# An attention stage on TensorE's two 64-row halves: head by head, with the row sums divided out after it

## The diff under test

- The attention stage uses TensorE as two halves of 64 rows. q high, q low, k high and k low are each held twice in their own tiles: rows 0 to 47 serve one chunk of 384 queries, rows 64 to 111 another. A step is one 128-key tile against both chunks. Scores are three pairs of matmuls (k high by q high with the row of maxima, k high by q low, k low by q high). Before, both low parts and the product of the two lows were in four full-height matmuls; that last product is now left out.
- The products split the 128 keys into two halves. Each half multiplies its rows of e high and e low into the banks of both chunks, in two rounds that cross over, with a semaphore between the rounds. The weights are v high, ones, zeros and v low in 112 columns, so v is stored that wide in memory.
- The maxima take one pair of matmuls a unit (two query tiles, 384 keys) instead of two matmuls.
- ScalarE keeps one exponential of 768 columns and one rounded copy a step; `e_full` has 4 slots, `e_hi` and `e_lo` 7. VectorE and GpSimd each make one half of `e_lo` in every step.
- The maxima are turned by VectorE and go to q's row by eight transfers a third of a head. The output is taken out 112 rows by 768 columns, three times a head, stored by channel, and its low part is added in memory by a GpSimd transfer. The division moves to the projection stage, where the reciprocals are spread over channels by a matmul; that stage's transposes go.

```diff
+ONE, LOW = HD, 64
+VW = LOW + HD
...
-        v = sb("v", [P, 2, NT, HEADS, 2, HD])
+        v = sb("v", [P, 2, NT, HEADS, VW])
...
+            pool.memset(v[:], 0.0).then_inc(v_filled, 1)
+            pool.wait_ge(v_filled, 1)
+            pool.memset(v[:, :, :, :, ONE:ONE + 1], 1.0).then_inc(v_filled, 1)
...
+    PAIRS = NCH // 2
+    STEPS = PAIRS * KT
     LAG = 4
-    SLOTS = 6
-    UNITS = QT * (NCH // 2)
+    FULLS, SLOTS = 4, 7
     KB = 64
-    MAX_FROM = 12
+    HT = N // 2 // P
+    UNITS = HT * NCH
+    THIRD = UNITS // PAIRS
+    MAX_FROM = 28
     AHEAD = STEPS - MAX_FROM
+    TAKE_AT, ADD_AT = LAG, LAG + 5
+    assert UNITS == STEPS and THIRD < AHEAD
...
+    def unit_at(h, n):
+        g, u = (h + 1, n - MAX_FROM) if n >= MAX_FROM else (h, n + AHEAD)
+        return (g, u) if 0 <= g < NHEAD else None
+    def ended_at(h, n, late):
+        for at, whose in ((n - late, h), (n - late + STEPS, h - 1)):
+            if at > 0 and at % KT == 0 and at <= STEPS and 0 <= whose < NHEAD:
+                return whose * PAIRS + at // KT - 1
+        return None
...
+        e_full = sb("e_full", [P, FULLS, 2, CHUNK])
         e_hi = sb("e_hi", [P, SLOTS, 2, CHUNK], F32R)
         e_lo = sb("e_lo", [P, SLOTS, 2, CHUNK], F32R)
+        o_t = sb("o_t", [VW, 2, 2, CHUNK])
+        mx_part = sb("mx_part", [P, 2, 2, HT, NCH])
+        mx = sb("mx", [P, 2, 32], F32R)
+        mx_t = sb("mx_t", [P, 2, 32])
...
+            def row(g, j):
+                turn = g * PAIRS + j
+                sp.wait_ge(mx_turned, turn + 1)
+                at_least(sp, row_in, turn * 128)
+                for x in range(2):
+                    to = f32(q_hi[x * KB + HD:x * KB + HD + 1, g % 2, j * CHUNK:(j + 1) * CHUNK]).rearrange("o (t r n) -> o t r n", t=3, n=32)
+                    for r in range(4):
+                        sp.dma_start(to[:, :, r], mx_t[32 * r + 3 * x:32 * r + 3 * x + 3, turn % 2]).then_inc(row_in, 16)
+            def store(turn):
+                sp.wait_ge(o_out, turn + 1)
+                at_least(sp, stored, turn * 16)
+                at_least(sp, sum_stored, turn * 16)
+                sp.dma_start(result(turn), o_t[0:HD, turn % 2].rearrange("p x n -> p (x n)")).then_inc(stored, 16)
+                sp.dma_start(sums_v[turn // PAIRS, turn % PAIRS].unsqueeze(0),
+                             o_t[ONE:ONE + 1, turn % 2].rearrange("p x n -> p (x n)")).then_inc(sum_stored, 16)
...
+            def lo_of(h, n):
+                pool.wait_ge(e_hi_made, h * STEPS + n + 1)
+                at_least(pool, o_done, h * STEPS + n - SLOTS + 1)
+                e = slot(h, n)
+                pool.tensor_tensor(e_lo[:, e, 0], e_full[:, full(h, n), 0], f32(e_hi[:, e, 0]), ALU.subtract).then_inc(lo_pool, 1)
+            def add_low(turn):
+                pool.wait_ge(stored, (turn + 1) * 16)
+                at_least(pool, added, turn * 16)
+                pool.dma_start(result(turn), o_t[LOW:VW, turn % 2].rearrange("p x n -> p (x n)"), accum_op=ALU.add).then_inc(added, 16)
...
+            def exponentials(h, n):
+                step = h * STEPS + n
+                act.wait_ge(s_done, step + 1)
+                at_least(act, lo_dve, step - FULLS + 1)
+                at_least(act, lo_pool, step - FULLS + 1)
+                act.activation(e_full[:, full(h, n)], ps_s[:, n % 2, :, 0:CHUNK], ACT.Exp, scale=float(HD) ** -0.5).then_inc(e_made, 1)
+            def round_off(h, n):
+                step = h * STEPS + n
+                act.wait_ge(e_made, step + 1)
+                at_least(act, o_done, step - SLOTS + 1)
+                act.activation(e_hi[:, slot(h, n)], e_full[:, full(h, n)], ACT.Copy).then_inc(e_hi_made, 1)
+            def take_out(turn):
+                act.wait_ge(o_done, (turn + 1) * KT)
+                at_least(act, stored, (turn - 1) * 16)
+                at_least(act, sum_stored, (turn - 1) * 16)
+                at_least(act, added, (turn - 1) * 16)
+                act.activation(o_t[:, turn % 2], ps_o[0:VW, :, 0:CHUNK], ACT.Copy).then_inc(o_out, 1)
+            def body(h, main, prev):
                 for n in range(STEPS):
+                    if ended_at(h, n, TAKE_AT) is not None:
+                        take_out(ended_at(h, n, TAKE_AT))
                     if main:
+                        exponentials(h, n)
+                    if main and n:
+                        round_off(h, n - 1)
+                    if prev and n == 0:
+                        round_off(h - 1, STEPS - 1)
...
+            def lo_of(h, n):
                 dve.wait_ge(e_hi_made, h * STEPS + n + 1)
                 at_least(dve, o_done, h * STEPS + n - SLOTS + 1)
+                e = slot(h, n)
+                dve.tensor_tensor(e_lo[:, e, 1], e_full[:, full(h, n), 1], f32(e_hi[:, e, 1]), ALU.subtract).then_inc(lo_dve, 1)
+            def maxima(g, u):
+                i, piece = divmod(u, NCH)
+                number = g * UNITS + u
                 if u == 0:
+                    at_least(dve, mx_folded, (g - 1) * PAIRS)
+                dve.wait_ge(m_done, number + 1)
+                dve.tensor_reduce(mx_part[:, g % 2, :, i, piece:piece + 1], max_banks(number), AX.X, ALU.max).then_inc(m_free, 1)
+            def fold(g, j):
+                turn = g * PAIRS + j
+                dve.wait_ge(m_free, g * UNITS + (j + 1) * THIRD)
+                at_least(dve, mx_turned, turn - 1)
+                dve.tensor_reduce(mx[:, turn % 2, 0:6].rearrange("p (x t) -> p x t", x=2), mx_part[:, g % 2, :, 3 * j:3 * j + 3],
+                                  AX.X, ALU.max).then_inc(mx_folded, 1)
+            def turn_row(g, j):
+                turn = g * PAIRS + j
+                at_least(dve, row_in, (turn - 1) * 128)
+                dve.wait_ge(mx_folded, turn + 1)
+                dve.transpose(mx_t[:, turn % 2], f32(mx[:, turn % 2])).then_inc(mx_turned, 1)
+            def body(h, main, prev):
                 for n in range(STEPS):
+                    if prev and n < 2:
+                        lo_of(h - 1, n - 2 + STEPS)
+                    if main and n >= 2:
+                        lo_of(h, n - 2)
+                    unit = unit_at(h, n)
+                    if unit is not None and unit[1] % THIRD == 0 and unit[1]:
+                        turn_row(unit[0], unit[1] // THIRD - 1)
+                    if unit is not None and unit[1] == 0 and unit[0]:
+                        turn_row(unit[0] - 1, PAIRS - 1)
+                    if unit is None and n == MAX_FROM and h == NHEAD - 1:
+                        turn_row(h, PAIRS - 1)
                     if unit is not None:
                         maxima(*unit)
+                        if unit[1] % THIRD == THIRD - 1:
+                            fold(unit[0], unit[1] // THIRD)
...
+            def maxima(g, u):
+                i, piece = divmod(u, NCH)
+                number = g * UNITS + u
                 if u == 0:
+                    pe.wait_ge(q_k_hi_in, (g + 1) * 64)
+                at_least(pe, m_free, number - 2 if number < AHEAD else number)
+                bank = max_banks(number)
+                for x in range(2):
+                    last = pe.matmul(bank[:, x], q_hi[half(x), g % 2, i * P:(i + 1) * P],
+                                     k_hi[half(x), g % 2, piece * CHUNK:(piece + 1) * CHUNK], start=True, stop=True)
+                last.then_inc(m_done, 1)
+            def scores(h, n, part):
+                p, t = divmod(n, KT)
+                cols, keys = slice(p * CHUNK, (p + 1) * CHUNK), slice(t * P, (t + 1) * P)
+                if part == 0:
+                    if t == 0:
+                        pe.wait_ge(row_in, (h * PAIRS + p + 1) * 128)
+                    at_least(pe, e_made, h * STEPS + n - 1)
+                    if h == 0 and n < 2:
+                        pe.wait_ge(m_free, AHEAD)
+                if part == 1 and n == 0:
+                    pe.wait_ge(lo_in, (h + 1) * 64)
+                k, q, rows = ((k_hi, q_hi, HD + 1), (k_hi, q_lo, HD), (k_lo, q_hi, HD))[part]
+                for x in range(2):
+                    last = pe.matmul(ps_s[:, n % 2, x, 0:CHUNK], k[half(x, rows), h % 2, keys], q[half(x, rows), h % 2, cols],
+                                     start=part == 0, stop=part == 2)
+                if part == 2:
+                    last.then_inc(s_done, 1)
+            def products(h, n, turn):
+                p, t = divmod(n, KT)
+                crossed = (n + turn) % 2
+                if turn == 0:
+                    if n == 0:
+                        pe.wait_ge(v_in_sem, (h + 1) * 16)
+                    if t == 0:
+                        at_least(pe, o_out, h * PAIRS + p)
+                    pe.wait_ge(e_hi_made, h * STEPS + n + 1)
+                    pe.wait_ge(lo_dve, h * STEPS + n + 1)
+                    pe.wait_ge(lo_pool, h * STEPS + n + 1)
+                else:
+                    pe.wait_ge(o_half, h * STEPS + n + 1)
+                for part in (e_hi, e_lo):
```

(228 more changed lines are left out.)

278 lines of the change are left out of this document (79 added, 199 removed).

## The program it belongs to

```python
local = conv7x7_depthwise(x); local = batch_norm(local)
qkv = layernorm(x_flat) @ qkv_w.T + qkv_b          # (B, N, 3, 8, 48)
q = q + layernorm(local_flat)
attn = softmax(einsum('bhnd,bhmd->bhnm', q, k) * 48**-0.5, axis=-1)
out = einsum('bhnm,bhmd->bhnd', attn, v)
out = x_flat + out @ proj_w.T + proj_b
```

## The kernel as it stood

| | before |
|---|---|
| median of three runs | 5597.0 us |
| profiled execution, its own time | 5600.54 us |
| span of the profile | 5598.5 us |
| PE busy | 5360.9 us (96%), 31032 matmuls |
| PEld busy | 5108.0 us |
| DVE busy | 3769.9 us (67%) |
| ACT busy | 3923.0 us (70%) |
| POOL busy | 2099.7 us (38%) |
| granted TensorE clock, mean | 0.984 |

### One profiled run, no edit

One profiled execution on the slowest core, in us unless ns is written; L12 is line 12 of the kernel. 1 busy time (PEld: TensorE's weight loads), 2 busy tenths in 40 slices (PEclk: granted clock), 3 DMA queues, 4 the chain that ended last, 5 costly groups with the idle time before them and its releaser, 6 DMA issues. The chain is left out here.

```text
span 5598.5 us, 88334 instructions
## 1 busy us (share of the span) xinstructions
PE 5360.9 (96%) x31032; PEld 5108.0 (91%) x31032; DVE 3769.9 (67%) x5933; ACT 3923.0 (70%) x5629; POOL 2099.7 (38%) x1028
## 2 busy tenths in 40 slices
PE   8989979999999999999999999999897889999999
PEld 7879968999999999999999999999887888989898
DVE  4456667777777777777777777777554545655655
ACT  6755537888888888888888888888726754434353
POOL 0013325666666666666666666666400000000000
PEclk9999979999999999999999999999999999999999
DMA  4468852122131221312213131131185431111111
GB/s 131 129 182 274 268 168 48 31 46 41 31 56 31 48 39 31 56 31 50 37 31 56 31 51 36 31 56 31 38 272 144 126 75 30 52 35 47 39 39 47
DMA packets 516707, 419.22 MB, mean 75 GB/s; under 512 B 342896, under 2 KB 497200, under 8 KB 506672
## 3 DMA queue, kind: packets, MB, share of 16 engines
q1 hardware_dynamic: 488432, 379.21, 28.9%
q10 hardware_dynamic: 27840, 34.37, 1.8%
HBM read 252.72 MB, written 160.43 MB: 74 GB/s over the span
## 5 line engine op out<-in xcount | busy, mean ns | idle before, releaser
L845 POOL TENSOR_TENSOR a_e_lo<-a_e_full,a_e_hi 128x768 fp32r<-128x768 f32 x864 | 1939.7, 2245 | 1298.3 <-ACT a_e_hi L855 1298.3
L918 DVE TENSOR_REDUCE a_mx_part<-a_ps_m 128x2 f32<-128x768 f32 x1700 | 1628.5, 958 | 729.7 <-PE a_ps_m L980 716.6
L886 ACT ACTIVATE a_e_full<-a_ps_s 128x768 f32<-128x768 f32 x1728 | 1405.2, 813 | 467.3 <-PE a_ps_s L998 467.3
L855 ACT ACTIVATE a_e_hi<-a_e_full 128x768 fp32r<-128x768 f32 x1728 | 1450.3, 839 | 0.0
L998 PE MATMUL a_ps_s<-a_q,a_k_hi 113*128 113x384 f32 x3456 | 1170.0, 339 | 1.7 <-DVE a_mx_part L918 1.7
L998 PE MATMUL a_ps_s<-a_q,a_k_lo 113*128 113x384 f32 x3456 | 1167.1, 338 | 0.0
L1012 PE MATMUL a_ps_o<-a_e_hi,a_v 128*97 128x384 f32 x3456 | 916.0, 346 | 5.1 <-ACT a_o_t L861 3.8
L980 PE MATMUL a_ps_m<-a_k_hi,a_q 112*128 112x384 f32 x3400 | 881.2, 340 | 33.7 <-DMA a_q<-q_lo 28.5
L1012 PE MATMUL a_ps_o<-a_e_lo,a_v 128*97 128x384 f32 x3456 | 882.1, 336 | 0.0
L911 DVE TENSOR_TENSOR a_e_lo<-a_e_full,a_e_hi 128x768 fp32r<-128x768 f32 x864 | 831.8, 963 | 36.6 <-ACT a_e_hi L855 36.6
L998 PEld LDWEIGHTS a_ps_s<-a_q,a_k_hi 113*128 113x128 f32 x3456 | 649.6, 188 | 22.8 <-issue 2.2
(11 more groups left out here) (147 smaller groups left out, 7158.2 us busy)
## 6 DMA issues: line engine op xcount, KB each, us to landing
local<-c_res ACTq DMA_DIRECT2D x192, 168.0 KB, 2.3
v<-n_v SPq DMA_DIRECT2D x24, 1152.0 KB, 7.1
a_v<-v SPq DMA_DIRECT2D x32, 864.0 KB, 14.8
a_k_hi<-k_hi SPq DMA_DIRECT2D x63, 432.0 KB, 6.8
a_k_lo<-k_lo SPq DMA_DIRECT2D x63, 432.0 KB, 16.0
c_band_raw<-in_taps SPq DMA_DIRECT2D x768, 24.0 KB, 2.0
c_x_raw<-in_x_conv SPq DMA_DIRECT2D x96, 144.0 KB, 2.2
n_xc<-in_x_tok SPq DMA_DIRECT2D x24, 576.0 KB, 6.7
```

Of the source, the lines that this page charges most:

```text
L845: pool.tensor_tensor(e_lo[:, e], e_full[:, e], f32(e_hi[:, e]), ALU.subtract).then_inc(lo_pool, 1)
L855: act.activation(e_hi[:, slot(par, n)], e_full[:, slot(par, n)], ACT.Copy).then_inc(e_hi_made, 1)
L886: act.activation(e_full[:, slot(par, n)], ps_s[:, n % 2, :, 0:CHUNK], ACT.Exp, scale=float(HD) ** -0.5).then_inc(e_made, 1)
L918: dve.tensor_reduce(mx_part[:, par, t, 2 * pair:2 * pair + 2], max_bank(h, u), AX.X, ALU.max).then_inc(mx_red[u % 2], 1)
```

## Timing with the edit

The kernel needs nearly the same time, 0.35% less.

The changed kernel takes 5579.59 us (median of five runs, 5576.37 to 5588.83) against 5600.88 us of the kernel before in the same comparison. The ratio is 0.9965, with a 95% interval of 0.9951 to 0.998: 0.35% faster, where 6.5% was forecast.

The account below looks back on a forecast made before the run. The prediction took ScalarE to bound the attention stage, at 1.63 us a step with waiting: 5,597 us less 372 us over 1,728 steps plus 10 us outside the loop gives about 5,235 us, range 5,080 to 5,480.

Parts of the forecast that it names:

- TensorE's two halves would run side by side: Attention stage: sixteen half-height matmuls a step fill eight slots of 0.172 us, 1.38 us, so TensorE no longer sets the pace.
- The rival of serial loads: Attention stage: sixteen weight loads a step do not overlap, 2.16 us, kernel about 6,140 us; chance of slower 0.11.
- VectorE would need about 1.4 us a step: Attention stage: VectorE keeps its 0.958 us maximum, plus half a subtraction every step instead of a whole one every second.
- ScalarE's floor: Attention stage: one exponential and one rounded copy a step, 0.813 and 0.839 us, overlapping a little, near 1.56 us.
- The 0.07 us of waiting: Attention stage: added a step for three close engines and a single pair of banks for the maximum, giving 1.63 us.
- the forecast 372 us: Attention stage: time saved over 1,728 steps when a step falls from 1.845 to 1.63 us.
- all outside the loop would cost 10 us: Outside the loop: wider v, adding store and round trip of sums and inverses, less the transposes that go, 10 us more.

## Looking back

### Why the prediction was wrong

- **That TensorE's two halves would run side by side, for matmuls and for weight loads: right.** Pairs follow each other at 0.17 us, and with GpSimd's subtractions left out 10,192 half-height matmuls and as many loads passed in 1,000 us. TensorE stopped setting the pace. The rival of serial loads (2.16 us a step, 6,140 us) fell.
- **That VectorE would need about 1.4 us a step, with half a subtraction in each: wrong, and this is the step that failed.** The price of the half was taken as half of the whole one, from a kernel in which the two engines met in the order that costs VectorE nothing. The main cause of the small gain is that VectorE's subtraction, which has two inputs in SBUF, stands still while GpSimd's subtraction runs. It took 0.909 us on average (0.541 to 3.880 us) where it takes 0.558 us without GpSimd's, 0.35 us more in each step; VectorE was busy 982 of 1,000 us and a step took 1.79 us. With the subtraction replaced by a reduction of one of its two inputs and every wait kept, VectorE's instruction took 0.553 us, and the kernel 5318.2 us in place of 5579.6 us. Without GpSimd's subtractions the kernel took 5198.1 us at 1.57 us a step.
- **Why it was cheap before.** In the kernel before, over 1,000 us of the attention stage, VectorE's whole-tile subtraction took 0.948 us each time and GpSimd's 2.27 us, against 1.86 us when the same whole-tile split was put into the changed kernel: GpSimd was the one that was held, and it was idle for 389 of 1,000 us. The change put both engines to work in every step, on two halves of the same tile, and in a window of 1,000 us 402 of VectorE's 559 subtractions then began while GpSimd's was running. Putting the whole-tile split back brought 84 us (5495.8 us), not all: VectorE's mean was still 1.109 us, with holds to 5.03 us, and with VectorE busy only 829 of 1,000 us something else limited that run too.
- **What the Trainium skill says of it.** "SBUF — State Buffer", section "Who interferes with whom", states that a VectorE instruction with two SBUF inputs contends with a GpSimd instruction that reads SBUF, that the one issued first is served and the other fully blocks, and that a VectorE instruction with one SBUF input outside the two-port modes does not contend. The runs here agree on who contends: 0.909 us with two inputs, 0.553 us with one. On the order they agree for the most part: in the kernel before, GpSimd started second all 271 times in 1,000 us and was the held one. But in the changed kernel two of VectorE's subtractions, of 3.88 and 2.11 us, were held although they started 0.27 and 0.40 us ahead of GpSimd's, both just behind the issue of an adding transfer on GpSimd.
- **That ScalarE's floor is near 1.56 us a step: right.** With GpSimd's subtractions out, a step took 1.57 us with ScalarE busy 978 of 1,000 us. The 0.07 us of waiting, 1.63 us in all, comes close to the 1.64 us a step of the run in which VectorE's instruction had one input, but by luck: the waiting there is in part TensorE's for GpSimd's late subtractions, which the forecast did not have. Of the forecast 372 us the attention stage gave 90; at 1,728 steps, 0.16 us a step more than forecast is 276 us.
- **That all outside the loop would cost 10 us: mis-sized.** The projection stage lost 82 us: 21.5 us more until its first store (the sums must be read, inverted, written and read again) and 60.3 us more for its 24 chunks. The second part is an order, not work: VectorE normalises the next chunk, for which it often has to wait for a transfer, before it takes out the finished one. TensorE waited 57.1 us for its banks, 2.6 us on average in 22 of the 24 chunks, and its granted clock came to 0.88 over 100 us, a mean of stretches at 0.50 (1.2 GHz) and at 1.00 (2.4 GHz). With the two swapped, the 24 stores took 128.0 us for 200.7, the clock was 1.00 and the kernel took 5491.8 us. The attention stage starting 17 us sooner, which was not forecast and whose cause is not known, offset some of it.
- **Not settled.** The run in which VectorE's instruction had one input and the one without GpSimd's subtractions lie 120 us apart. That is read as GpSimd's in-order wait for a store ahead of its adding transfer, behind which TensorE waited 75.1 us for GpSimd's subtractions; it was not tried alone. The part of the 21.5 us that the round trip of the inverses takes was not measured by itself either.

### What to carry to other kernels

When two engines share a job, price the split with both running and look at min and max of each instruction, not only the mean: a mean far above the minimum (0.909 against 0.541 us here) points to a hold, and the engine that paid was mostly the one that started second. A reorganisation that takes the bottleneck away can also take away the order that let the holds fall on an idle engine. Where VectorE is close to full, look for a form of its work with one SBUF input, or for one that leaves GpSimd's subtraction out; both runs that showed the price here leave out a subtraction, so what a true replacement costs is not shown. In a stage that loses the slack of a bank, take out the finished result before preparing the next input.

### What was not expected of the hardware

- A held VectorE instruction did not get in between GpSimd instructions that follow without a gap: it lasted 3.30 us across three of about 1.06 us each, and up to 5.03 us across two of whole tiles. Holds across more than one were few, 9 of 559 in the window.
- Two half-height loads cost no more time than one full-height load: a pair of 112 columns took 0.17 us together, and of 128 columns a load of 48 rows took 0.190 us and one of 113 rows 0.189 us. The pairs followed at 0.17 us, as did the single full-height matmuls of before.
- The waits for banks in the projection stage cost TensorE more than themselves. Behind some of them, in the timeline of the kernel after, three matmuls took 1.16 us in place of 0.68 us: the granted clock was 0.50 (1.2 GHz) from 4069 to 4071 us and 1.00 (2.4 GHz) from 4072 to 4074 us. Behind the next wait of 1.95 us, which ended at 4076.10 us, it stayed at 1.00, so no length of wait is shown that brings the lower clock about:

```profile
4067.14 0.76 PE L1189 MATMUL p_ps_y<-p_o_hi,w_hi 128*128 128x384 f32 x3 [1.95 <-DVE p_yt L1169]
...
4070.03 1.16 PE L1189 MATMUL p_ps_y<-p_o_lo,w_hi 128*128 128x384 f32 x3
...
4072.42 0.68 PE L1189 MATMUL p_ps_y<-p_o_lo,w_hi 128*128 128x384 f32 x3
```
